# Issuing the stores of the row maxima from ScalarE's queue instead of SyncE's

**Profiler page.** The page is one execution under the profiler, slowest core; times in us unless marked ns, Lnnn a source line. Parts: engine busy times, 40 slices in busy tenths (PEclk is TensorE's granted clock), DMA queues, the critical chain, the costliest instruction groups (busy, mean ns, idle before and its releaser), DMA issues.

```text
span 377.7 us, 8957 instructions
## 1 busy us (share of the span) xinstructions
PE 312.3 (83%) x3376; PEld 199.3 (53%) x3376; DVE 283.1 (75%) x690; ACT 191.2 (51%) x363; POOL 186.2 (49%) x185
## 2 busy tenths in 40 slices
PE   0534599866499998998798989999999999999994
PEld 0312379755377864444586944444887444334441
DVE  6483999889498898897888778885865776657651
ACT  1210118444155755567455456465666667546551
POOL 2255294920019196674758486754001654615552
PEclk9999999989599999999999899999999999999999
DMA  3359535425501150000161600010100000010000
GB/s 101 73 173 254 232 82 125 117 48 132 159 3 38 41 126 0 3 2 0 52 161 27 148 2 0 2 43 1 31 5 3 1 2 0 1 30 0 1 2 28
DMA packets 22259, 21.19 MB, mean 56 GB/s; under 512 B 7292, under 2 KB 19496, under 8 KB 21160
## 3 DMA queue, kind: packets, MB, share of 16 engines
q1 hardware_dynamic: 20792, 20.03, 20.0%
q10 hardware_dynamic: 1424, 0.59, 0.6%
HBM read 16.35 MB, written 4.26 MB: 55 GB/s over the span
## 4 chain that ended last, share of the span: by engine, by line
PE 48%; DVE 20%; DMA 10%; issue 6%; ACT 6%; DVEq 4%; SPq 3%; POOL 2%; POOLq 0%; ACTq 0%
PE ot L760 4%; PE rows L713 3%; PE st L734 3%; PE st L743 3%; PE st L690 3%; PE rows L690 3%; PE st L692 3%; PE rows L692 3%; PE st L691 3%; PE rows L691 3%; DVE work L668 3%; DVEq L488 3%; PE rows L714 3%; DMA oh_s<-in_onehot 2%; DVE negmax L612 2%
## 5 line engine op out<-in xcount | busy, mean ns | idle before, releaser
L380 POOL TENSOR_TENSOR work<-work 128x512 f16<-128x512 f32 x68 | 80.0, 1180 | 63.9 <-ACT work L405 63.8
L365 POOL TENSOR_TENSOR q_rel<-q_rep,qm_s 96x512 f16<-96x512 f16 x64 | 73.9, 1188 | 18.6 <-PE st L743 11.4
L441 ACT ACTIVATE p_s<-st 128x512 f32<-128x512 f32 x96 | 55.1, 596 | 46.4 <-PE st L743 45.8
L713 PE MATMUL rows<-er_s,q_rel 72*128 72x16 f16 (+15 forms) x256 | 47.9, 248 | 21.0 <-DVE negmax L612 15.5
L612 DVE TENSOR_REDUCE negmax<-rows 128x2 f32<-128x32 f32 (+15 forms) x128 | 52.8, 434 | 15.0 <-PE rows L714 14.2
L337 POOL TENSOR_TENSOR rstd<-var,half_s 128x2 f32<-128x2 f32 x16 | 12.4, 777 | 100.6 <-DVE var L497 100.6
L714 PE MATMUL rows<-k_h,q_row 128*128 128x16 f16 (+15 forms) x256 | 48.0, 248 | 0.0
L405 ACT CAST work<-work 128x512 f16<-128x512 f32 x68 | 41.6, 612 | 11.3 <-DVE work L674 10.1
L743 PE MATMUL st<-q_key,k_key 97*128 97x128 f16 x384 | 39.2, 225 | 8.2 <-DMA q_key<-max_dram 8.2
L734 PE MATMUL st<-q_rel,er_s 100*128 100x64 f16 x768 | 40.4, 196 | 2.2 <-ACT p_s L441 2.0
L713 PEld LDWEIGHTS rows<-er_s,q_rel 72*128 72x128 f16 x256 | 25.1, 107 | 32.4 <-DVE negmax L612 22.7
(11 more groups left out here) (121 smaller groups left out, 627.6 us busy)
## 6 DMA issues: line engine op xcount, KB each, us to landing
q_rep<-q_dram SPq DMA_DIRECT2D x8, 768.0 KB
work<-in_w1T SPq DMA_DIRECT2D x1, 2176.0 KB, 8.5
q_kb<-q_dram SPq DMA_DIRECT2D x8, 192.0 KB, 6.9
k_key<-k_dram SPq DMA_DIRECT2D x8, 192.0 KB, 6.9
work<-in_w2T SPq DMA_DIRECT2D x1, 1088.0 KB, 5.2
q_dram<-q_h SPq DMA_DIRECT2D x8, 128.0 KB, 1.9
k_dram<-k_h SPq DMA_DIRECT2D x8, 128.0 KB, 1.8
out<-work SPq DMA_DIRECT2D x4, 256.0 KB, 2.3
```

The costliest lines, as they stand in the source:

```text
L365: ins = nc.gpsimd.tensor_tensor(q_rel[0:96, b % 2, 2 * n:2 * n + 2, :].rearrange("p h (n i) -> p h n i", i=QI), q_rep[:, b % 2, 2 * n * S: ...
L380: nc.gpsimd.tensor_tensor(act_parts[:, e % LAG, 1, :], act2[:, e % 2, :], act_parts[:, e % LAG, 0, :], ALU.subtract).then_inc(act_split, 1)
L441: nc.scalar.activation(p_s[:, half + kt, m, :], st[n % 2][:, :], ACT.Exp).then_inc(exp_ready, 1)
L713: mm(o, q_rel8[:, p, 128 * blk:128 * blk + 128], er8_s[:, u:u + L], start=(c == 0), stop=False)
```

**Starting point.**

| | before |
|---|---|
| median of 3 runs | 379.09 us (378.21 to 379.36) |
| the profiled execution's own time | 379.47 us, span 377.7 us |
| PE / DVE busy | 83% / 75% |
| ACT / POOL busy | 51% / 49% |
| chain that ended last | PE 48%, DVE 20%, DMA 10%, ACT 6%, SyncE's queue 3% |
| q1 (SyncE's issues) | 20792 packets, 20.03 MB |
| q10 (ScalarE's issues) | 1424 packets, 0.59 MB |
| max_dram<-max_row, issue to landing | min 1.9, median 2.5, max 7.1 us, 8 of them |

**Task.**

```python
QK = jnp.einsum('bhsd,bhtd->bhst', q, k)
attn = (QK + Srel) / math.sqrt(dh)
attn = jnp.where(causal[None, None], attn, -jnp.inf)
attn = jax.nn.softmax(attn, axis=-1)
out = jnp.einsum('bhst,bhtd->bhsd', attn, v)
```

**Modification.** The store leaves SyncE's part of step mT and goes behind the ACTIVATE that writes max_row in ScalarE's part, with two waits ahead of it: for that ACTIVATE, and (from batch 2 on) for the load of two batches ago out of the same half of max_dram. SyncE still waits for the landing, and still issues the load.

```diff
@@ block.sync
                 if name == "mT":
-                    sp.wait_ge(mT_ready, b + 1)
-                    sp.dma_start(max_dram[b % 2].rearrange("(h n i) -> n h i", h=H, i=DH),
-                                 max_row[:, :].rearrange("n (h i) -> n h i", h=H)).then_inc(max_stored, 16)
                     sp.wait_ge(max_stored, 16 * (b + 1))
                     if b >= 2:
                         sp.wait_ge(st_done, NTILE * (b - 1))
@@ block.scalar
                     nc.scalar.activation(max_row[:, :], misc[0:2 * NMAX, 0:128], ACT.Copy, scale=1.0 / MAX_UNIT)\
                         .then_inc(mT_ready, 1)
+                    act.wait_ge(mT_ready, b + 1)
+                    if b >= 2:
+                        act.wait_ge(max_loaded[b % 2], 16 * (b // 2))
+                    act.dma_start(max_dram[b % 2].rearrange("(h n i) -> n h i", h=H, i=DH),
+                                  max_row[:, :].rearrange("n (h i) -> n h i", h=H)).then_inc(max_stored, 16)
```

**Outcome.** New time over old: 0.996, so close to no change.

The median is 377.63 us (376.06 to 379.36, 20 runs) against 379.12 us for the kernel before in 20 runs: 1.49 us less, a ratio of 0.996 with a 95% interval of 0.9942 to 0.9977.

What follows compares the result with a forecast made beforehand. The prediction took TensorE's 8.24 us wait for batch 2's maxima as the only place where their row holds the kernel up. It summed 379.1 - 1.9 + 1.0 = 378.2 us and predicted 378.1 us, range 375.6 to 380.4 us.

Steps and rivals of the forecast that it cites:

- Where the change acts: The row of the maxima holds the kernel up in batch 2 only, where TensorE sits idle for 8.24 us.
- The gain: Batch 2: store lands by 94 us, load back near 97.8 in place of about 99.75 us; about 1.9 us gained.
- The price: ScalarE's wait and issue, 0.5 us per batch; half of four in batches 1, 3, 5, 7 lost: 1.0 us.
- The sum: Whole kernel: 379.1 - 1.9 + 1.0 = 378.2 us.
- The way to a loss: Load back stays late behind q_rep, most of eight ScalarE issues reach the chain: 382 us; slower given 0.21.
- the larger gain: Batch 2's load back not held by transfers ahead, landing near 95.5 us: about 376 us; no chance of its own.

**Why the prediction was right.**

**The main cause.** The kernel got 1.49 us faster because batch 2's store of the maxima was issued 0.22 us ahead of the loads of q_kb and k_key (192 KB each, for batch 3), where it had been issued 0.40 us behind the second of them. It landed 7.50 us after q_rep's issue in place of 9.23 us, and TensorE's one wait for it fell from 8.24 to 6.55 us. What follows the wait took as long as before: from there to batch 3's maxima 18.36 us (99.33 to 117.69 us) against 18.34 us (99.88 to 118.22 us). The earlier issue (0.28 us after ScalarE begins to write the maxima in place of 1.33 us) and the place ahead of the two loads go together; no run parted them. The packets speak for the place: before, three quarters of the store's moved from 96.0 us on, when those of the two loads were ending (96.94 us); after, the store's were through by 96.6 us, while those of the two loads went on until 97.73 us. The own queue is not what helped: with all stores left on SyncE's queue and batch 2's alone issued ahead of q_kb and k_key, the wait was 6.86 us and the time 378.32 us against 379.99 us (ratio 0.9951, 0.9925 to 0.9977), the whole gain. One thing is not parted from it: over the executions TensorE's mean granted clock was a little higher too (0.980 with the whole change run once more, and 0.980 with this kernel, against 0.976 for the kernel before beside them), and how much of the time gained goes with that is not shown.

**Where the change acts: right.** The prediction said that batch 2 alone matters. With every store but batch 2's moved to ScalarE the ratio was 0.9998 (0.9971 to 1.0026), and the stretch from batch 2's to batch 3's maxima took 28.02 us, near the 28.41 us of before. With only batch 2's moved the stretch was 26.69 us (26.84 us with the whole change). In time that last kernel came to 0.9986 (0.9962 to 1.001), which fits a gain and none alike.

**The gain: the size right by luck, the way to it wrong.** The forecast was 1.9 us, the wait became 1.69 us shorter. But the prediction had the store land by 94 us on a queue of its own, and the load back then stand behind q_rep, q_kb and k_key until about 97.8 us. Instead the store itself took 6.42 us, until 97.55 us, and the load back went out into an almost idle set of DMA engines (DMA share 0.09 from 97.5 to 98.0 us). The held transfer was the store. A queue of its own let only a quarter of it pass the 768 KB in flight, and making its packets few did not help either: written in 32 runs of 256 bytes in place of 512 of 16 it landed in 1.4 us elsewhere and in 6.6 us here. Whether a load back issued at 94 us would have been held was not tried. The two errors cancel: in both pictures the load back can move only when the transfers of q_rep, q_kb and k_key have ended or are about to.

The Trainium skill, DMA: Bandwidth & Descriptors, section "Issuing engines are not separate DMA queues", says that transfers issued by different engines run on the same 16 DMA engines and that spreading the issues only saves the sequencer's time. The runs agree: the same gain on either queue. Its section "Queues, rings and completion order" says that a completion increment lands only after every earlier write of that DMA engine, across its queues. That is not what held this store: in 32 runs, 36 of the 48 packets on its queue moved only after 95.5 us, so the writes themselves were late, and not their completion alone. The same section has each DMA engine take turns between its queues, a whole packet of several descriptors from one before it goes to the next. No run here shows how much of q_rep's load makes one such packet; the trace shows a quarter of the store move at once and the rest stand until q_rep's load was ending.

**The price: not shown.** The prediction added 1.0 us: half of four issues on ScalarE at 0.5 us each, in the batches where an instruction that TensorE soon needs stands right behind. One issue costs about that: the copy of xnT in batch 3 started 0.64 us after max_row where it had been 0.18 us, 0.46 us later, and the issue itself took 0.31 us, not 0.42 us. But the seven moves without batch 2 left the time at 0.9998, with an interval of about 1 us to either side. The whole change, run beside the kernel with batch 2's store moved up within SyncE's list, was 0.76 us above it (379.08 us), the way a price would show, with intervals that overlap. A price of up to 1 us is neither shown nor excluded. The sum, 378.2 us for a measured 377.63 us, would have been 377.2 us without it (379.1 - 1.9).

**The rivals.** The way to a loss, most of the eight issues reaching the end with no gain, did not come about. Nor did the larger gain, with the load back near 95.5 us. It needed the transfers out of the way, and that has its own price: with q_rep, q_kb and k_key issued after the load back, TensorE's wait fell to 2.52 us, yet the time was 1.003 (0.9994 to 1.0065), for VectorE then waited 3.3 us for q_rep and ScalarE 6.2 us for the weights behind it.

**What to carry to other kernels.**

A small transfer on the critical path can be held by the large ones issued ahead of it, on its own queue or on another's; before moving it to another engine's queue, look at what is issued in the microsecond before it, and try moving it up in the list it is in. Issuing the large transfers later is no free gain either: ask who waits for them next, since here 5.7 us of one wait came back as two others.

**What was not expected.**

- A store of 8 KB on a queue with nothing else in it took 6.42 us to land while 768 KB were in flight on another, against a median of 2.3 us; in 32 runs of 256 bytes in place of 512 of 16 bytes the median was 1.4 us, and the slowest still 6.6 us. A quarter of its packets moved at once; nearly all the others moved when the 768 KB were ending.
- TensorE went on after the issue of batch 2's load back of 8 KB in 1.65 us in the trace before (98.23 to 99.88 us), in 1.78 us after, and in 3.45 us in another execution of the same kernel. That spread is as large as the gain.
